# A third engine fetches rows: one tile of every 16th chunk moves from GpSimd's gather to ScalarE's row transfers

## The edit

- ScalarE fetches tile 6 of chunks 16, 32, ..., 192, in both layers: 8 rows in every step into a new buffer `landed_act`, and when all 128 have landed, one copy into the ring. GpSimd leaves that tile out; the gather of tile 0 of these chunks counts double on the semaphore.
- In the first layer the fetch stands at the end of ScalarE's step. In the second it stands between the step's first two copies.
- The exponential of `exp_fac` goes from the end of a step to the beginning of the next (lag 3 to 4, and 2 to 3).
- Flags and edge rows are loaded for two chunks with one set of DMAs, in every second step; the edge buffers are two pairs instead of four singles.
- ScalarE's loop body is 16 steps instead of 8, and the second layer's loads of ScalarE begin once the table of the layer is stored.

```diff
+WIDE = 2 * UNROLL
+SECOND = [k for k in range(WIDE, NCH - 2, WIDE)]
+RPS = P // WIDE
...
                     for s in whole_slots(k // UNROLL, k)[:SPC - aided(k)]:
+                        if k in SECOND and s == SPC - 2:
+                            continue
...
-                                             ).then_inc(L[f"z_loaded_{k % NZ}"], 16)
+                                             ).then_inc(L[f"z_loaded_{k % NZ}"], 32 if k in SECOND and s == 0 else 16)
...
+            def keep_act(L, m, u, b, zz, w, freed):
+
+                k = m * UNROLL + u
+                if u == 0 and (b == 0 if not isinstance(m, int) else k in SECOND):
+                    act.wait_ge(L["act_rows"], m * (8 * P))
+                    act.wait_ge(freed, k - NZ + 1)
+                    act.activation(zz[0][:, SPC - 2, 0:w], landed_act[:, 0:w], ACT.Copy).then_inc(s_act_kept, 2)
+
+            def fetch_act(L, m, u, b, tab, w):
+
+                b = m % 2 if isinstance(m, int) else b
+                k = (m - b + 2) * UNROLL
+                if isinstance(m, int) and k not in SECOND:
+                    return
+                if u == 0:
+                    act.wait_ge(s_act_list, (2 * L["second_so_far"] + m) * 16 + 16)
+                    if b == 0 and late(m, m):
+                        act.wait_ge(s_act_kept, 2 * L["second_so_far"] + m)
+                apart(act)
+                _, at_ = nc.values_load_multi_w_load_instructions(
+                    src_act[0:1, u * RPS:(u + 1) * RPS], engines=[act.engine], min_val=0, max_val=N - 1,
+                    skip_runtime_bounds_check_because="src holds node numbers")
+                for p in range(RPS):
+                    row = b * HW + u * RPS + p
+                    act.dma_start(landed_act[row:row + 1, 0:w], tab[ds(at_[p], 1), :]).then_inc(L["act_rows"], 16)
+                if u == UNROLL - 1:
+                    if b == 0:
+                        list_act(k, 1)
+                    elif not isinstance(m, int) or k + WIDE in SECOND:
+                        list_act(k + WIDE, 0)
...
-                exp_fac(L, m, u, 3)
                 load_flags(L, m, u, 0)
+                keep_act(L, m, u, b, z0, XW, L["sum_done"])
+                fetch_act(L, m, u, b, xtab, XW)
...
                 keep_rows(L, m, u, z1, D, s_sum_h_eh)
+                exp_fac(L, m, u, 3)
...
                     act.activation(V[s2][:, :, D:P], bank(4).rearrange("p (s c) -> p s c", c=D), ACT.Copy).then_inc(s_exp_out, 1)
 
+                keep_act(L, m, u, b, z1, D, s_sum_h_eh)
+                fetch_act(L, m, u, b, htab, D)
+
...
-                        act.wait_ge(L["max_done"], k - 3)
+                if live(m, k) and not off:
+                    if late(m, n8):
+                        act.wait_ge(L["max_done"], k - 6)
                     for h in range(2):
...
+                        part = negd[ds(h * HALF + k * CH, 2 * CH)].rearrange("(a e) -> a e", a=1)
+                        act.dma_start(neg[p4][h * D:(h + 1) * D, 0:2 * CH], part.to_broadcast([D, 2 * CH])).then_inc(L[f"neg_loaded_{p4}"], 16)
```

More of the change, by code:

```diff
@@ L44, in ring, with pair @@
     return d % NZ, m * (UNROLL // NZ) + d // NZ
+def pair(m, u, lag):
+    d = u - lag
+    return d // 2 % 4, m * (UNROLL // 8) + d // 8, d % 2 * CH
 def live(m, k):
@@ L54, in late, with run_steps @@
     return not isinstance(m, int) or count > 0
-def run_steps(eng, lags, step, ahead=0):
+def run_steps(eng, lags, step, ahead=0, body=UNROLL):
     total = NCH + lags
-    loops = (NCH - HEAD - ahead) // UNROLL
+    loops = (NCH - HEAD - ahead) // body
+    per = body // UNROLL
     for s in range(HEAD):
         step(s // UNROLL, s % UNROLL)
[L63 to L66, removed]
+    with eng.Fori(HEAD // UNROLL, HEAD // UNROLL + loops * per, per) as m:
+        for b in range(per):
+            for u in range(UNROLL):
+                if per == 1:
+                    step(m, u)
+                else:
+                    step(m + b, u, b)
+    for s in range(HEAD + loops * body, total):
         step(s // UNROLL, s % UNROLL)
@@ L73, in edge_loads @@
         return 2
-    left = min(max(E - HALF - k * CH, 0), CH)
+    left = min(max(E - HALF - k // 2 * 2 * CH, 0), 2 * CH)
     return 1 + (left >= P) + (left % P > 0)
@@ L161, in gnn_kernel @@
         src_row = sb("src_row", [1, P], i32)
+        landed_act = sb("landed_act", [P, XW])
+        src_act = sb("src_act", [1, HW], i32)
         zring = sb("zring", [P, NZ * SPC * XW])
@@ L179, in gnn_kernel @@
         z1 = [t[:, 0:SPC * D].rearrange("p (s c) -> p s c", c=D) for t in z]
-        neg = [sb(f"neg{i}", [P, CH + 1], bf16) for i in range(4)]
+        neg = [sb(f"neg{i}", [P, 2 * CH + 1], bf16) for i in range(4)]
         M = [carve(CH) for _ in range(2)]
@@ L218, in carve1 @@
             return ap
-        ed = [carve1(CH) for _ in range(2)] + [edge_more[:, i * CH:(i + 1) * CH] for i in range(2)]
+        ed_pair = [carve1(2 * CH), edge_more]
+        ed = [t[:, i * CH:(i + 1) * CH] for t in ed_pair for i in range(2)]
         edT = [carve1(CH) for _ in range(2)]
@@ L291, in gnn_kernel @@
             "onehot_ready", "sum_done", "acc_done", "aligned", "n_product", "sum_ready", "rows_done",
-            "dve_epi", "centred", "squared", "var_ready", "std_ready", "join_product", "join_part", "join_done", "join_ready", "join_exp", "rows_low", "rows_high", "rows_kept", "row_list")
+            "dve_epi", "centred", "squared", "var_ready", "std_ready", "join_product", "join_part", "join_done", "join_ready", "join_exp", "rows_low", "rows_high", "act_rows")
         own = (("xn_ready", "prodT", "prodTs", "w2_product", "x1_ready", "x1_kept", "x1T", "x1Ts", "h_product", "hl_product",
@@ L297, in gnn_kernel @@
             layers.append({n: sem(f"{n}{L}") for n in both_layers + own[L]})
+            layers[L]["aided_so_far"] = L * len(AIDED)
+            layers[L]["second_so_far"] = L * len(SECOND)
+        s_rows_kept = sem("rows_kept")
+        s_row_list = sem("row_list")
+        s_act_kept = sem("act_rows_kept")
+        s_act_list = sem("act_row_list")
         s_sdst_edge = sem("sdst_of_edges")
@@ L410, in list_rows @@
                 sp.dma_start(src_row[:, :],
-                             src[ds(i * (NZ * CH) + first, P)].rearrange("(a e) -> a e", a=1)).then_inc(L["row_list"], 16)
+                             src[ds(i * (NZ * CH) + first, P)].rearrange("(a e) -> a e", a=1)).then_inc(s_row_list, 16)
             def fetch_rows(L, tab, w, i):
-                sp.wait_ge(L["row_list"], i * 16 + 16)
+                sp.wait_ge(s_row_list, (L["aided_so_far"] + i) * 16 + 16)
                 for half, done in enumerate(("rows_low", "rows_high")):
                     if not isinstance(i, int):
-                        sp.wait_ge(L["rows_kept"], 2 * i + half - 1)
+                        sp.wait_ge(s_rows_kept, 2 * (L["aided_so_far"] + i) + half - 1)
                     apart(sp)
@@ L470, in _ @@
             g.iota(iota_i[:, :], pattern=[[1, P]], base=0, channel_multiplier=0).then_inc(s_const, 1)
-            for t, value in ((ones[:, :], 1.0), (zring.rearrange("p (s c) -> p s c", c=XW)[:, :, D:D + 1], 1.0), (zero[:, :], 0.0), (tiny[:, :], 1e-30), (WRd[:, :], 0.0), (bndM[:, :], -BIG), (neg[0][:, CH:CH + 1], 0.0),
-                             (neg[1][:, CH:CH + 1], 0.0), (neg[2][:, CH:CH + 1], 0.0), (neg[3][:, CH:CH + 1], 0.0), (W1b[:, :], 0.0), (xs[:, NT - 1, :], 0.0),
+            for t, value in ((ones[:, :], 1.0), (zring.rearrange("p (s c) -> p s c", c=XW)[:, :, D:D + 1], 1.0), (zero[:, :], 0.0), (tiny[:, :], 1e-30), (WRd[:, :], 0.0), (bndM[:, :], -BIG), (neg[0][:, 2 * CH:2 * CH + 1], 0.0),
+                             (neg[1][:, 2 * CH:2 * CH + 1], 0.0), (neg[2][:, 2 * CH:2 * CH + 1], 0.0), (neg[3][:, 2 * CH:2 * CH + 1], 0.0), (W1b[:, :], 0.0), (xs[:, NT - 1, :], 0.0),
                              (W2d[:, :], 0.0), (WHd[:, :], 0.0), (WLd[:, :], 0.0)):
@@ L557, in load_flags @@
             def load_flags(L, m, u, lag):
-                k, s4, n4, _, _ = lagged(m, u, lag)
-                if live(m, k):
-                    if late(m, n4):
-                        act.wait_ge(L["max_done"], k - 3)
+                k, _, _, _, _ = lagged(m, u, lag)
+                p4, n8, off = pair(m, u, lag)
+                if live(m, k) and not off:
+                    if late(m, n8):
+                        act.wait_ge(L["max_done"], k - 6)
                     for h in range(2):
-                        part = negd[ds(h * HALF + k * CH, CH)].rearrange("(a e) -> a e", a=1)
-                        act.dma_start(neg[s4][h * D:(h + 1) * D, 0:CH], part.to_broadcast([D, CH])).then_inc(L[f"neg_loaded_{s4}"], 16)
+                        part = negd[ds(h * HALF + k * CH, 2 * CH)].rearrange("(a e) -> a e", a=1)
+                        act.dma_start(neg[p4][h * D:(h + 1) * D, 0:2 * CH], part.to_broadcast([D, 2 * CH])).then_inc(L[f"neg_loaded_{p4}"], 16)
@@ L566, in load_edges @@
             def load_edges(m, u, lag):
```

(55 more changed lines are left out.)

## The program it belongs to

```python
# layer 0 (one score per edge)
h_trans = features @ W_att_w.T + W_att_b
e = leaky_relu((s_src[src] + s_dst[dst] + bias) * scaling, 0.2)
exp_e = exp(e - segment_max(e, dst)[dst])
alpha = exp_e / (segment_sum(exp_e, dst)[dst] + 1e-9)
h_neigh = segment_sum((features @ W1_w.T + W1_b)[src] * alpha[:, None], dst)
h_out = leaky_relu(x + h_neigh + (x * h_neigh) @ W2_w.T + W2_b, 0.2)
x = layernorm(x + h_out)
# layer 1 (a softmax for each of 64 columns)
h = x @ W_fc.T
eh = edge_attr @ W_fcr.T
alpha = segment_softmax(eh, dst)
agg = segment_sum(alpha * (h[src] + eh), dst)
h_new = relu(where(deg > 0, agg + h @ loop_W, h))
x = layernorm(x + h_new)
```

## Baseline

| | |
|---|---|
| time, median of 3 | 4165.35 us (4162.64 to 4165.75) |
| profiled execution: time, span | 4171.48 us, 4169.7 us |
| GpSimd (POOL) busy | 3049.8 us, 73% |
| TensorE (PE) busy | 2992.0 us, 72% |
| VectorE (DVE) busy | 2431.0 us, 58% |
| ScalarE (ACT) busy | 635.8 us, 15% |
| chain that ended last: POOL, issue | 65%, 23% |
| ScalarE's busy tenths over the first layer | 0 to 1 |
| ScalarE's busy tenths over the second layer | 1 to 2 |
| granted clock of TensorE, 300 to 1900 us, and 2250 to 4100 us | 1.00 and 0.67 |

### Its profile

How to read it: one execution, slowest core, us unless ns; L and a number is a source line. 1 busy time by engine, 2 the same in 40 slices (tenths; PEclk the granted TensorE clock), 3 DMA queues, 4 the chain that set the end, 5 groups by cost and what they waited for, 6 DMA issues and landing times.

```text
span 4169.7 us, 80898 instructions
## 1 busy us (share of the span) xinstructions
PE 2992.0 (72%) x15386; PEld 2708.1 (65%) x15387; DVE 2431.0 (58%) x5319; ACT 635.8 (15%) x1605; POOL 3049.8 (73%) x3229
## 2 busy tenths in 40 slices
PE   3766666666666666666778778878877878877784
PEld 2766666666666666666767666767766767666664
DVE  6665555555555555555665555555555555555556
ACT  1110110110000000100231111111111111111112
POOL 6777777777777777777357777777777777777774
PEclk9999999999999999999976666666667666667765
DMA  5221222111221112221033232323323222232321
GB/s 144 43 45 43 43 41 43 41 43 42 42 43 41 41 43 43 42 43 41 20 73 69 66 69 66 68 66 70 69 66 69 67 68 68 67 70 66 69 67 27
DMA packets 413811, 234.05 MB, mean 56 GB/s; under 512 B 303447, under 2 KB 361604, under 8 KB 412901
## 3 DMA queue, kind: packets, MB, share of 16 engines
q0 software_dynamic: 101632, 105.79, 13.2%
q10 hardware_dynamic: 280118, 107.61, 10.1%
q1 hardware_dynamic: 31406, 15.06, 1.5%
HBM read 222.86 MB, written 5.30 MB: 55 GB/s over the span
## 4 chain that ended last, share of the span: by engine, by line
POOL 65%; issue 23%; DVE 5%; PE 3%; DMA 2%; DVEq 2%; ACT 1%; SPq 0%; ACTq 0%
POOL zring L483 65%; DVEq L340 1%; PE ps L794 1%; DVE ps L1072 1%; DVE arena L1074 1%; DMA zring<-xtab,srcT 1%; PE ps L814 1%; PE ps L823 1%; DVE arena L1364 0%; PE ps L839 0%; DVE ps L1150 0%; PE ps L769 0%; DMA wl<-in_L_gnn_W_att_b_dram 0%; DVE arena L1155 0%; DMA negd<-arena 0%
## 5 line engine op out<-in xcount | busy, mean ns | idle before, releaser
L483 POOL DMA_INDIRECT zring<-htab,srcT x1588 | 1504.6, 948 | 504.7 <-issue 484.0
L483 POOL DMA_INDIRECT zring<-xtab,srcT x1524 | 1448.6, 951 | 464.8 <-issue 460.2
L814 PE MATMUL ps<-ident,arena 128*128 128x128 f32 x1616 | 419.3, 441 | 484.2 <-ACT arena L609 484.2
L794 PE MATMUL ps<-arena,big 128*128 128x32 f32 x3232 | 607.5, 356 | 213.1 <-issue 108.9
L794 PEld LDWEIGHTS ps<-arena,big 128*128 128x128 f32 x3232 | 586.5, 281 | 250.1 <-issue 250.0
L814 PEld LDWEIGHTS ps<-ident,arena 128*128 128x128 f32 x1616 | 360.2, 328 | 510.8 <-ACT arena L609 441.4
L1072 DVE TENSOR_TENSOR_SCAN ps<-neg,arena,ps 128x512 f32<-128x512 bf16 x402 | 518.0, 1289 | 59.7 <-issue 32.3
L794 PE MATMUL ps<-arena,zring 128*65 128x32 f32 x3232 | 395.6, 297 | 197.4 <-DVE acc L1121 102.1
L794 PEld LDWEIGHTS ps<-arena,zring 128*65 128x65 f32 x3232 | 370.8, 229 | 212.7 <-issue 212.7
L1074 DVE TENSOR_TENSOR_SCAN arena<-neg,ps 128x512 f32<-128x512 bf16 x404 | 493.1, 1220 | 13.8
L769 PEld LDWEIGHTS ps<-drop,pick 128*128 128x128 f32 x1616 | 372.1, 300 | 172.2 <-issue 172.2
(11 more groups left out here) (180 smaller groups left out, 2639.0 us busy)
## 6 DMA issues: line engine op xcount, KB each, us to landing
neg<-negd ACTq DMA_DIRECT2D x808, 64.0 KB
landed<-xtab SPq DMA_DIRECT2D x3072, 0.3 KB
landed<-htab SPq DMA_DIRECT2D x3072, 0.2 KB
big<-in_edge_attr_dram ACTq DMA_DIRECT2D x202, 128.0 KB
arena<-in_edge_attr_dram ACTq DMA_DIRECT2D x200, 128.0 KB
zring<-htab,srcT POOLq DMA_INDIRECT x1588
zring<-xtab,srcT POOLq DMA_INDIRECT x1524, 2.4
big<-sdd SPq DMA_DIRECT2D x1, 3136.0 KB, 11.9
```

Source lines behind the costliest of these rows:

```text
L483: g.indirect_dma_start(zz[k % NZ][0:rows_, s, 0:w], None, tab[:, :], bass.IndirectOffsetOnAxis(ap=srcT[0:rows_, k * SPC + s:k * SPC + s + ...
L794: last = pe.matmul(bank(5 + s % 2, 0, NW)[0:rows_, :], lhs[b][:, s, 0:rows_], oh[s2][:, s, 0:NW], start=s < 2, stop=s >= SPC - 2)
L814: last = pe.matmul(bank(s2, i * P, (i + 1) * P), eb[:, i * P:(i + 1) * P], ident[:, :], start=True, stop=True)
```

## Timing with the edit

Faster: a run takes 0.65% less time than it did.

The changed kernel takes 4138.04 us (median of 4 runs, 4135.42 to 4138.51), the kernel before 4164.99 us (4 runs). The ratio is 0.9935, with a 95% interval of 0.9918 to 0.9952: 27 us faster, between 20 and 34. That lies inside the predicted 4129 to 4165 us and 1 us from the predicted 4137.

The account below looks back on a forecast made before the run. The prediction took GpSimd's gathers to set the time: 4165 us less 30 us for 24 gathers is 4135 us, plus 1 or 2 us for the second layer's first edge rows, giving 4137 us, range 4129 to 4165.

Parts of the forecast that it names:

- 1.26 us a tile: GpSimd, both layers: a gather's busy time plus 0.31 us issue; 24 gathers fewer take 30 us off the path.
- 4.2 us a step: ScalarE: eight single-row transfers a step at SyncE's 0.52 us each, register loads included.
- That this is swallowed: Second layer: the second copy starts 0.6 to 0.9 us late; transposes begin over 3 us after the exponential, so nothing follows.
- a gain of 1 us a step: ScalarE: flags and edge rows issued half as often save about 1 us of the 4.2 us a step.
- the sum: Whole kernel: 4165 - 30 = 4135 us, plus 1 or 2 us for the second layer's first edge rows.
- ScalarE's sum of work: First layer: ScalarE is busier with waiting than with work, so 4.2 us fit into a step of 10.
- the gap of 3.6 us: Second layer, ScalarE: free time between the copy ending at 3002.54 and that starting at 3006.15, where the fetch goes.
- The fear: SyncE and ScalarE row streams slow each other by a quarter: 83 us, ending near 4350 us; slower by over 0.2%: 0.14.
- The term that was not there: Second layer's start: first edge rows now wait for the stored table, adding 1 or 2 us.

## Review

### Why the prediction was right, and where it was not exact

**What sets the time.** The kernel became 27 us faster because GpSimd issues 24 gathers fewer, and its gathers, 65% of the chain that ended last, and the issue time in it, 23%, still make up most of the time. The prediction said so: it took GpSimd's gathers for the only thing that counts, at 1.26 us a tile with busy and issue time, 30 us for 24 tiles. The runs show it. With all gathers put back on GpSimd and everything else of the change kept, the kernel took 4169.08 us beside 4165.81 us of the kernel before. With the 24 gathers left out and not one row fetched by ScalarE it took 4137.24 us, the changed kernel's time. So the 24 gathers are worth 29 to 31 us, and the rest of the change takes back 0 to 3 of them. The Trainium skill, page "DMA: Bandwidth & Descriptors", section "SWDGE vs HWDGE vs iDMA", says that for a DMA issued from GpSimd a core of GpSimd builds the descriptors by program, and for those of SyncE and ScalarE hardware does. The trace agrees so far as it shows GpSimd busy for 948 ns with every gather.

**What the rows cost ScalarE.** It was put at 4.2 us a step by SyncE's rate of 66.27 us for 128 rows. In the second layer of the changed kernel the first of the eight transfers is issued 0.96 us after the start of the copy ahead of it (the middle of 174 steps, 0.93 to 1.39 us), and the eight take 3.2 us (3.1 to 3.65 us). The size was right.

**That this is swallowed.** The claim was that the second copy would be 0.6 to 0.9 us late in a step, and that nothing would follow from it, as every step waits for rows. In the step looked at it was 0.9 us late, but over the second layer it was more than 0.5 us late in 55 of 185 steps only, and in the middle step not at all. VectorE still waited 465.0 us for rows in 1800 us of the second layer (498.3 us before). Most of the missing 33 us are not the rows' doing: with all gathers kept and no row fetched it waited 481.0 us, with the rows fetched and thrown away 473.8 us. The prediction counted the halved number of flag and edge transfers as a gain of 1 us a step. They now stand together in every second step, and VectorE's waits for ScalarE's copies grew from 20.5 to 35.9 us even without rows. The bunched transfers are the likely reason, as the waits stay (38.7 us) with the exponential back in its old place, but no run changed them alone. This too came out of the slack.

**A cost that was put at nothing.** The swallowing was not quite complete. With all gathers on GpSimd the kernel took 4169.08 us with the rows fetched and 4166.75 us without, ten runs each on one chip, and in the traces the first layer's gathers last 1.6 us longer with the rows (1.5 us with the 24 gathers left out). What lengthens them was not tested. This cost of about 2 us was not in the sum.

**What the account did not contain.** In the first layer the prediction argued from ScalarE's sum of work, that 4.2 us fit into a step of 10. It held there, but in the second layer such a sum is not enough. No run moved the fetch in the first layer, so that the argument held there may be luck. With the fetch moved to the end of the second layer's step, where ScalarE has as much time in all, the kernel took 4154.38 us: 16 of the 27 us were given back. VectorE then waited 515.7 us for ScalarE's first copy of the step and not once for rows between 2250 and 4050 us. Its adds of rows came 9.97 us apart where GpSimd needs 9.79 us for a chunk, and the stretch behind the last gather grew by 12 us. A theory that blamed a ring of waits through the factor's exponential fell: with that exponential back ahead of the fetch the adds still came 9.97 us apart, the last add started 11.1 us behind the last gather instead of 11.8, and the ratio was 0.9957 against 0.9974. The first copy is the one that VectorE waits for, and the fetch must stand behind it. The prediction was right about the place between the copies because it read the gap of 3.6 us there, not because ScalarE was idle for 85% of the span.

**Two issuing engines.** The fear was that single rows from two engines slow each other by a quarter, to 4350 us. They did not: SyncE needed 66.14 us for 128 rows, 66.27 us before. ScalarE's two edge transfers, now twice as large, take 1.12 us in the middle, 1.05 us before, and 1.12 us also where it fetches no rows. The same page of the Trainium skill says, under "Issuing engines are not separate DMA queues", that transfers from several engines interleave on the same 16 DMA engines, and that issuing from more of them saves only the issue time on the sequencer. Here just that issue time was the bottleneck, and the trace agrees: the gain is GpSimd's issue and busy time of 24 gathers.

**The term that was not there.** 1 to 2 us were added for the second layer's first edge rows, which now wait for the stored table. From the last gather to the end it took 68.03 us, 67.96 us before, and a version with all gathers and no row transfers, but with this wait, had a ratio of 1.0002. At the layer's start VectorE's first add came 17.9 us after the last gather of its chunk (15.3 us before), but the next four steps took 6 to 7 us each where GpSimd needs about 10 us for a chunk, and by the eighth chunk the pipeline had caught up. So this term measured 0. The sum without it is 4135 us, 3 us under the measured 4138.04. The predicted 4137 us comes within 1 us of it with the help of luck: a term of 1 to 2 us that measured 0 stood where the rows' 2 us were left out. Both sums are inside the interval of the measurement.

### What to carry to other kernels

When one engine's issue rate sets the time, work taken from it is worth its issue plus busy time per item, and who gets it matters little so long as the receiver's delays end before the bottleneck's results come. An engine's idle share does not say where it can take more: look for the gap in its step that ends with a wait on something late, and put the work there, behind the item that others wait for. A backlog in a ring shows first in a new wait in place of the old one, then as time behind the bottleneck's last item, while the bottleneck itself looks as fast as ever. How much slack the consumers have can be read where they have items in stock, at the start of a layer: here 6 to 7 us a step against 9.8 us for a chunk.

### What the runs showed of the hardware that was not expected

The granted clock of TensorE in the records fell into two groups for one and the same kernel, with no difference in time. Of the four runs of the changed kernel three have a mean of 0.60 to 0.61 and one has 0.85, at 4135.42 to 4138.24 us and 4138.51 us. With all gathers and no row transfers one run had 4165.64 us at 0.849 and one 4165.62 us at 0.599. In the profiled executions the first layer, 300 to 1900 us, stands at 1.00 before (2.4 GHz) and at 0.50 after (1.2 GHz), and yet TensorE's groups are alike there. Before, then after; the columns are line, engine, operation, count, busy us, mean ns, idle us:

```profile
L814 PE MATMUL ps<-ident,arena 128*128 128x128 f32 x1304 | 338.4, 441 | 381.3 <-ACT arena L609 381.3
L794 PE MATMUL ps<-arena,zring 128*65 128x32 f32 x2608 | 319.2, 297 | 170.8 <-DVE acc L1121 91.7 <-issue 79.1
```

```profile
L886 PE MATMUL ps<-ident,arena 128*128 128x128 f32 x1312 | 340.3, 441 | 370.8 <-ACT arena L673 370.8
L866 PE MATMUL ps<-arena,zring 128*65 128x32 f32 x2632 | 322.3, 297 | 175.9 <-DVE acc L1196 97.5 <-issue 78.3
```

441 and 297 ns at either level. The ends of matmuls are modelled in this profile, so this alone would not prove that the array ran at the same speed; but the starts keep their distances too (in a step near 1006 us the next group of TensorE starts 1.87 us after this one in both), and the time does not follow the clock. Whether the record or the clock is odd stays open. Here a granted clock of half is no reason for a time.

ScalarE issued its single rows in 0.39 to 0.46 us each, with about 1 us of register loads for eight ahead of them, 0.5 us a row in all: no dearer than SyncE's 0.52 us with its loads in it. And the two at once slowed neither SyncE's issue (66.1 us for 128 rows) nor, in the second layer, GpSimd's gathers (948 ns).
